# The deviations of a transformer layer's norms: from ScalarE's logarithm and exponential to GpSimd's power, with four slots in the first norm

**Trace summary.** How to read it: one execution, slowest core, us unless ns; L and a number is a source line. 1 busy time by engine, 2 the same in 40 slices (tenths; PEclk the granted TensorE clock), 3 DMA queues, 4 the chain that set the end, 5 groups by cost and what they waited for, 6 DMA issues and landing times.

```text
span 2577.9 us, 46759 instructions; the slowest of 8 cores (2569.4 to 2577.9 us)
## 1 busy us (share of the span) xinstructions
PE 2294.3 (89%) x16408; PEld 1131.5 (44%) x16408; DVE 1234.5 (48%) x1680; ACT 1416.4 (55%) x1755; POOL 413.1 (16%) x410
## 2 busy tenths in 40 slices
PE   3759989999888998999974799999987899999997
PEld 2325545554334444444433355555533444444443
DVE  4747756666425442222234466666654544222223
ACT  5319979999932333222216399999998233322221
POOL 5038800000003321111120000000000333101111
PEclk8879989999989999999986899999999899999999
DMA  8444430004411120111135120200050321011111
GB/s 186 70 141 135 129 67 18 18 17 79 107 74 67 66 74 33 43 48 54 53 84 154 29 41 17 41 18 18 18 115 1 131 74 67 33 42 50 50 57 66
DMA packets 61743, 166.63 MB, mean 65 GB/s; under 512 B 13522, under 2 KB 29906, under 8 KB 59604
## 3 DMA queue, kind: packets, MB, share of 16 engines
q1 hardware_dynamic: 51028, 119.60, 14.1%
q0 software_dynamic: 10496, 44.05, 8.5%
HBM read 130.04 MB, written 39.85 MB: 66 GB/s over the span
## 4 chain that ended last, share of the span: by engine, by line
PE 75%; DVE 8%; POOL 4%; issue 4%; DMA 3%; ACT 2%; SPq 2%; DVEq 0%; ACTq 0%; POOLq 0%
PE ps L441 40%; PE ps L539 25%; PE ps L527 8%; DMA arena<-x 2%; PE ps L445 2%; POOL arena L389 1%; DVE bnst L772 1%; POOL arena L387 1%; SPq L197 1%; DMA arena<-bexp 1%; SPq L215 1%; ACT arena L1019 1%; DVE arena L817 1%; POOL arena L396 0%; DMA arena<-wqkv_a 0%
## 5 line engine op out<-in xcount | busy, mean ns | idle before, releaser
L441 PE MATMUL ps<-arena 128*128 128x512 bf16 (+1 forms) x5392 | 1206.5, 382 | 55.1 <-DVEq L765 15.5
L1065 ACT ACTIVATE arena<-ps 128x1024 bf16<-128x1024 f32 x1024 | 997.9, 1025 | 167.4 <-PE ps L527 156.6
L539 PE MATMUL ps<-arena 64*128 64x512 bf16 (+1 forms) x7296 | 910.2, 359 | 32.5 <-DMA arena<-wqkv_a 12.6
L441 PEld LDWEIGHTS ps<-arena 128*128 128x128 bf16 x5392 | 497.0, 100 | 616.1 <-issue 100.6
L539 PEld LDWEIGHTS ps<-arena 64*128 64x128 bf16 x7296 | 393.6, 94 | 405.4 <-issue 262.3
L527 PE MATMUL ps<-arena 64*128 64x512 bf16 x2048 | 412.8, 385 | 48.5 <-DMA arena<-arena 28.3
L1011 ACT ACTIVATE rstd<-mv,cpool 128x1 f32<-128x1 f32 x128 | 37.4, 292 | 347.2 <-DVE mv L776 287.7
L895 DVE RECIPROCAL arena<-arena 128x512 f32<-128x512 f32 x64 | 214.6, 3353 | 7.0 <-DVE arena L890 0.5
L445 PE MATMUL ps<-identb,arena 128*128 128x128 bf16 x1024 | 87.5, 235 | 136.5 <-ACT arena L1040 94.8
L772 DVE BATCH_NORM_STATS2 bnst<-arena 128x6 f32<-128x512 f32 x256 | 164.7, 685 | 90.0 <-DMA arena<-x 45.5
L527 PEld LDWEIGHTS ps<-arena 64*128 64x128 bf16 x2048 | 122.1, 95 | 188.5 <-issue 127.4
(11 more groups left out here) (108 smaller groups left out, 1277.9 us busy)
## 6 DMA issues: line engine op xcount, KB each, us to landing
arena<-x SPq DMA_DIRECT2D x64, 512.0 KB, 4.1
arena<-arena SPq DMA_DIRECT2D x512, 32.0 KB, 1.9
xscr<-arena SPq DMA_DIRECT2D x32, 512.0 KB, 2.6
arena<-xscr SPq DMA_DIRECT2D x32, 512.0 KB, 3.7
out<-arena SPq DMA_DIRECT2D x32, 512.0 KB, 2.6
arena<-wqkv_a POOLq DMA_DIRECT2D x8, 1536.0 KB, 14.5
arena<-aexp POOLq DMA_DIRECT2D x32, 256.0 KB, 3.4
arena<-bexp POOLq DMA_DIRECT2D x32, 256.0 KB, 3.6
```

The source lines that it names most:

```text
L441: return t.matmul(out, lhsT, rhs, start=(c == 0), stop=(c == last), skip_group_check=True)
L539: i = t.matmul(banks[w], l_[hf * 64:hf * 64 + 64, :], r_[hf * 64:hf * 64 + 64, :], start=start, stop=stop, tile_position=(hf * 64, 0), ski ...
L1065: c.activation(out=bv(O_P + (k % 6) * 2048, 1024), in_=ps[:, b * 512:(b + 2) * 512], func=AF.Exp, scale=0.125).then_inc(sem["ex"], 1)
```

**Old kernel.**

| what | value |
|---|---|
| time, median of 3 runs (lowest to highest) | 2644.11 us (2596.38 to 2887.41) |
| the profiled execution's own time; its span | 2579.55 us; 2577.9 us |
| busy: PE, ACT, DVE, POOL | 89%, 55%, 48%, 16% of the span |
| chain that ended last, by engine | PE 75%, DVE 8%, POOL 4%, issue 4%, DMA 3%, ACT 2% |
| idle time of PE ahead of its transposes (L445) | 136.5 us, 94.8 of it behind the first norm's ACT L1040 |
| idle time of DVE ahead of its norm (L789) | 100.9 us, behind the deviation, ACT L1013 |
| idle time of PE between 870 and 1330 us behind DVE's norm (L789) | 4.5 us |
| ACT L1011, L1013, L1035 (logarithm, exponential, scaled mean) | 37.4, 26.0, 9.4 us busy; 292, 203, 294 ns each |

**Computes.**

```python
def _layernorm(x, axis=-1, eps=1e-5):
    m = jnp.mean(x, axis=axis, keepdims=True)
    v = jnp.var(x, axis=axis, keepdims=True)
    return (x - m) / jnp.sqrt(v + eps)

# x is (16, 2048, 1024) float32; two sequences of 2048 tokens per core
x = x + attn_a(_layernorm(x), w_q, w_k, w_v, w_o)        # 16 heads of 64, rotary tables, softmax
x = x + ffn(_layernorm(x), G1_R, G2_R, G1_I, G2_I, ...)  # 1024 x 1024 matrix M built from G1, G2
x = x + attn_b(_layernorm(x), Wqkv, bqkv, Wproj, bproj, gamma)  # one head of 1024, decay mask in 128-blocks
x = x + ffn(_layernorm(x), G1_R, G2_R, G1_I, G2_I, ...)
```

**Change tried.** GpSimd takes every deviation: it adds eps to the variance and raises the sum to the power of -0.5 (a constant column), each operation after a semaphore wait on the one before. In the first norm it also multiplies the negative mean by the deviation; VectorE's negated copy of the mean and ScalarE's three operations for each tile go. In the first norm mean, deviation and their product have four slots instead of two, so the statistics may run four tiles ahead of ScalarE's norm. GpSimd's part stands in its program where the diff shows it: in the first norm behind the weight loads, elsewhere between its bias additions.

```diff
--- before.py
+++ after.py
@@ -75,7 +75,7 @@
         return self.n.get(name, 0)
 
 
-SEMS = ("init", "bias", "xl0", "xl1", "xl2", "xl3", "xl4", "xl5", "xl6", "bn", "ag", "nmr", "sta", "stb", "lg", "rsa", "rsb", "nma", "nmb",
+SEMS = ("init", "bias", "xl0", "xl1", "xl2", "xl3", "xl4", "xl5", "xl6", "bn", "sta", "stb", "lg", "veps", "rsl", "rsa", "rsb", "nma", "nmb",
         "tpa", "tpb", "tea", "teb", "tabi", "tv", "pv", "freq", "tabg", "tabl", "wg0", "wg1", "pw0", "pw1", "pcm", "pcv",
         "wvps", "mqs", "bb", "bbv", "bbs", "colm", "colv", "rep", "bprow", "vf", "va", "vd", "qm", "rpm", "ro",
         "sh0", "sh1", "sm", "ex", "av", "rc", "hv", "hf", "yn", "yt", "mld0", "mld1", "mm", "mo", "ms", "vones", "wo", "wm", "wq", "wvp",
@@ -129,9 +129,8 @@
         fcol = sb("fcol", [128, 1])
         bnst = sb("bnst", [128, 4 * 12])
         mv = sb("mv", [128, 8])
-        nmean = sb("nmean", [128, 2])
-        nmr = sb("nmr", [128, 2])
-        rstd = sb("rstd", [128, 8])
+        nmr = sb("nmr", [128, 4])
+        rstd = sb("rstd", [128, 4])
         recb = sb("recb", [128, 2])
         dmat = sb("dmat", [128, 128])
         ps = es.enter_context(nc.psum_tensor("ps", [128, 4096], F32))
@@ -288,6 +287,25 @@
             def load_mat(off, src, name):
                 for h in range(4):
                     g_.dma_start(out=bv(off + h * 4096, 2048), in_=src[:, h * 2048:(h + 1) * 2048]).then_inc(sem[name], 16)
+
+            def deviation(ab, slot):
+
+                k, r = ab * 4 + slot * 2, ab * 2 + slot
+                a = "ab"[ab]
+                g_.wait_ge(sem["st" + a], n.up("st" + a))
+                g_.tensor_scalar(out=rstd[:, r:r + 1], in0=mv[:, k + 1:k + 2], scalar1=float(EPS), scalar2=None,
+                                 op0=ALU.add).then_inc(sem["veps"], 1)
+                g_.wait_ge(sem["veps"], n.up("veps"))
+                return g_.tensor_tensor(out=rstd[:, r:r + 1], in0=rstd[:, r:r + 1], in1=cpool[:, 2:3], op=ALU.pow)
+
+            def deviation1(i):
+
+                ab, slot = i % 4 // 2, i % 2
+                deviation(ab, slot).then_inc(sem["rsl"], 1)
+                g_.wait_ge(sem["rsl"], n.up("rsl"))
+                k, r = ab * 4 + slot * 2, ab * 2 + slot
+                g_.tensor_scalar(out=nmr[:, r:r + 1], in0=mv[:, k:k + 1], scalar1=-1.0, scalar2=rstd[:, r:r + 1],
+                                 op0=ALU.mult, op1=ALU.mult).then_inc(sem["rs" + "ab"[ab]], 1)
 
             def value_ones():
                 g_.memset(AP(ar, O_V // 2 + 64, [[ARENA // 2, 128], [192, 64], [1, 64]]), 1.0).then_inc(sem["vones"], 1)
@@ -354,6 +372,8 @@
                     load_mat(O_YQ, wv_b, "pw0")
                     load_mat(O_YQ + 16384, wp_b, "pw0")
                 load_group(1)
+                for i in range(NT):
+                    deviation1(i)
                 if q == 0:
                     g_.wait_ge(sem["dece"], 1)
                     g_.affine_select(dmat[:, :], dmat[:, :], [[1, 128]], ALU.is_ge, 0.0, base=0,
@@ -412,15 +432,18 @@
                 g_.wait_ge(sem["brow"], 32 * (q + 1))
                 for i in range(NT + 1):
                     if i < NT:
+                        deviation(0, i % 2).then_inc(sem["rsa"], 1)
                         x_ = fv(XSLOT[i % 4], 1024)
                         g_.wait_ge(sem["nma"], 48 * q + 16 + i + 1)
                         g_.tensor_tensor(out=x_, in0=x_, in1=browf, op=ALU.add).then_inc(sem["pa"], 1)
                     if i >= 1:
+                        deviation(1, (i - 1) % 2).then_inc(sem["rsb"], 1)
                         x_ = fv(XSLOT[(i - 1) % 4], 1024)
                         g_.wait_ge(sem["nmb"], 16 * q + i)
                         g_.tensor_tensor(out=x_, in0=x_, in1=browb, op=ALU.add).then_inc(sem["pb"], 1)
                 fence()
                 for i in range(NT):
+                    deviation(0, i % 2).then_inc(sem["rsa"], 1)
                     x_ = fv(XSLOTB[i % 5], 1024)
                     g_.wait_ge(sem["nma"], 48 * q + 32 + i + 1)
                     g_.tensor_tensor(out=x_, in0=x_, in1=browf, op=ALU.add).then_inc(sem["pa"], 1)
@@ -766,27 +789,21 @@
                 for k in ("fPE", "fACT"):
                     v.wait_ge(sem[k], stage[0])
 
-            def stats(x_, ab, slot, first=False):
+            def stats(x_, ab, slot):
 
                 for h in range(2):
                     v.bn_stats(out=bnst[:, ab * 24 + slot * 12 + h * 6:ab * 24 + slot * 12 + h * 6 + 6],
                                in_=x_[:, h * 512:(h + 1) * 512]).then_inc(sem["bn"], 1)
                 v.wait_ge(sem["bn"], n.up("bn", 2))
                 k = ab * 4 + slot * 2
-                i = v.bn_aggr(out=mv[:, k:k + 2], in_=bnst[:, ab * 24 + slot * 12:ab * 24 + slot * 12 + 12])
-                if first:
-
-                    i.then_inc(sem["ag"], 1)
-                    v.wait_ge(sem["ag"], n.up("ag"))
-                    i = v.tensor_scalar(out=nmean[:, slot:slot + 1], in0=mv[:, k:k + 1], scalar1=-1.0, scalar2=None, op0=ALU.mult)
-                i.then_inc(sem["sta" if ab == 0 else "stb"], 1)
+                v.bn_aggr(out=mv[:, k:k + 2], in_=bnst[:, ab * 24 + slot * 12:ab * 24 + slot * 12 + 12]).then_inc(sem["sta" if ab == 0 else "stb"], 1)
 
             def norm(x_, ab, slot, xh):
 
-                k = ab * 4 + slot * 2
+                k, r = ab * 4 + slot * 2, ab * 2 + slot
                 a = "ab"[ab]
                 v.wait_ge(sem["rs" + a], n.up("rs" + a))
-                v.tensor_scalar(out=bv(O_XH + xh * 2048, 1024), in0=x_, scalar1=mv[:, k:k + 1], scalar2=rstd[:, k + 1:k + 2],
+                v.tensor_scalar(out=bv(O_XH + xh * 2048, 1024), in0=x_, scalar1=mv[:, k:k + 1], scalar2=rstd[:, r:r + 1],
                                 op0=ALU.subtract, op1=ALU.mult).then_inc(sem["nm" + a], 1)
 
             def link(inst):
@@ -794,12 +811,12 @@
                 v.wait_ge(sem["tv"], n.up("tv"))
 
             def first_stats(q, i):
+
                 v.wait_ge(sem[f"xl{i % 7}"], 16 * n.up(f"xl{i % 7}"))
-
-                if i >= 2:
-                    v.wait_ge(sem["nma"], 48 * q + i - 1)
-                stats(fv(XSLOT1[i % 7], 1024), 0, i % 2, True)
-                n.up("rsa")
+                if i >= 4:
+                    v.wait_ge(sem["nma"], 48 * q + i - 3)
+                stats(fv(XSLOT1[i % 7], 1024), i % 4 // 2, i % 2)
+                n.up("rsa" if i % 4 < 2 else "rsb")
 
             def tables():
                 pos, ang, red, aux = tq_[0], tq_[1], tq_[2], tq_[3]
@@ -1003,15 +1020,6 @@
                 for k in ("fPE", "fDVE"):
                     c.wait_ge(sem[k], stage[0])
 
-            def deviation(ab, slot):
-
-                k = ab * 4 + slot * 2
-                a = "ab"[ab]
-                c.wait_ge(sem["st" + a], n.up("st" + a))
-                c.activation(out=rstd[:, k:k + 1], in_=mv[:, k + 1:k + 2], func=AF.Ln, bias=epsc).then_inc(sem["lg"], 1)
-                c.wait_ge(sem["lg"], n.up("lg"))
-                c.activation(out=rstd[:, k + 1:k + 2], in_=rstd[:, k:k + 1], func=AF.Exp, scale=-0.5).then_inc(sem["rs" + a], 1)
-
             def turn(ab, b, tile):
 
                 a = "ab"[ab]
@@ -1029,16 +1037,12 @@
 
                 for i in range(NT + 1):
                     if i < NT:
-                        slot = i % 2
-                        deviation(0, slot)
-                        c.wait_ge(sem["rsa"], n.at("sta"))
-                        c.activation(out=nmr[:, slot:slot + 1], in_=nmean[:, slot:slot + 1], func=AF.Copy,
-                                     scale=rstd[:, 2 * slot + 1:2 * slot + 2]).then_inc(sem["nmr"], 1)
-                        c.wait_ge(sem["nmr"], n.up("nmr"))
+                        r, rs = i % 4, "rs" + "ab"[i % 4 // 2]
+                        c.wait_ge(sem[rs], n.up(rs))
                         if i >= 2:
                             c.wait_ge(sem["tpa"], 48 * q + i - 1)
-                        c.activation(out=bv(O_XH + slot * 2048, 1024), in_=fv(XSLOT1[i % 7], 1024), func=AF.Identity,
-                                     scale=rstd[:, 2 * slot + 1:2 * slot + 2], bias=nmr[:, slot:slot + 1]).then_inc(sem["nma"], 1)
+                        c.activation(out=bv(O_XH + i % 2 * 2048, 1024), in_=fv(XSLOT1[i % 7], 1024), func=AF.Identity,
+                                     scale=rstd[:, r:r + 1], bias=nmr[:, r:r + 1]).then_inc(sem["nma"], 1)
                     if i >= 1:
                         turn(0, 4 + (i - 1) % 2, i - 1)
                     if i >= 4 and i % 2 == 0:
@@ -1076,10 +1080,6 @@
                         turn(0, 4, i - 1)
                     if i >= 2:
                         turn(1, 5, i - 2)
-                    if i < NT:
-                        deviation(0, i % 2)
-                    if 1 <= i <= NT:
-                        deviation(1, (i - 1) % 2)
                     if i >= 2:
                         c.wait_ge(sem["vm"], n.up("vm"))
```

(7 more changed lines are left out.)

**Predicted.** TensorE was taken to bound most of the kernel, so only the two first norms could move the end much; +22 - 13 - 2 = +7 us gave about 2600, lifted to 2608 us for upward spread, range 2578 to 2660.

**Outcome.** New time over old: 1.0096, so slower.

| | kernel before | changed kernel |
|---|---|---|
| median time beside each other | 2596.38 us (9 runs) | 2607.89 us (9 runs) |
| ratio to before, 95% interval | 1 | 1.0096 [1.0074, 1.0117] |
| span of the cores in the profiled execution | 2569.4 to 2577.9 us | 2589.9 to 2606.2 us |

The kernel became slower by about 1%, 25 us. (The 2644 us with which the prediction had to start came from three runs of which two were disturbed; undisturbed ones of the kernel before lie between 2580 and 2596 us, and the ratio is taken from undisturbed runs of both.)

What follows compares the result with a forecast made beforehand.

Steps and rivals of the forecast that it cites:

- The figure and the sum: Whole kernel: +22 - 13 - 2 = +7 us on 2579.6 and 2596, about 2600 us, lifted to 2608 for upward spread.
- The late start: First sequence's first norm: GpSimd free only at 55.8 us, tables begin about 23 us later, about +22 us.
- the step that failed: First sequence's first norm: tile 11's statistics need tile 7's norm, near 76 us, and end near 77.5.
- The gain in the second sequence: Second sequence's first norm: ScalarE's pair of tiles falls from 6.9 to about 5.1 us, 13 us less for 16 tiles.
- The other norms: Norms other than the two first ones: shorter waits give perhaps 2 us of gain.
- The strongest doubt: First sequence: TensorE's weight products absorb the tables' delay, only the gains remain, about 2580 us; no chance of its own given.

**Why the prediction's figure came out and its direction and sum did not.**

The main cause of the outcome: in the first sequence the first norm can begin only when GpSimd has worked off its chain for the rotary frequencies, a memset and nine weight loads, at 55.6 us. ScalarE's first norm moves from 14.2 to 58.5 us, VectorE's rotary tables wait behind the statistics of tile 11, and the first rotary product comes 38.2 us later. With that one norm put back on ScalarE, and everything else changed, the kernel takes 0.9952 [0.9935, 0.9968] of the time before, where the whole change takes 1.0096 [1.0074, 1.0117]. The second sequence's first norm, where GpSimd is free in time, gives back only 16 us.

**The figure and the sum.** 2608 us was forecast and 2607.9 measured, but that they agree is luck. The sum had +7 us, on times of 2580 and 2596 us, and the last 8 us were put on top for the upward spread of the times; read against the median of 2644 us that was given, 2608 us forecasts a faster kernel. Beside each other the changed kernel was slower by 25 us, not by 7: the two errors, in the starting time and in the sum, met in the figure.

**The late start: right in mechanism, mis-sized; here is the step that failed.** The prediction had GpSimd free at 55.8 us, tile 7's norm done near 76, tile 11's statistics right behind it near 77.5, and so 22 us lost until the first rotary product. GpSimd was free at 55.6 us and tile 7's norm was done at 75.9, but tile 11's statistics ended at 95.2 us on the same core, and 38.2 us were lost. The step that failed is that these statistics need tile 7's norm and nothing else: the wait for tile 11's own data stood in the sum at nothing. Its load alone took 26.18 us, from 67.31 to 93.49 us. There are seven slots for x; while no norm runs, none comes free, and from 30 to 56 us the DMA engines moved 25 GB/s where they had moved 169. The reloads begin at 59.8 us, just behind the 5.8 MB of weights that GpSimd had issued from 50.8 us on, and a tile of 512 KB took 24.4 us to land in the median. With the weight loads moved ahead of the chain, and GpSimd free no earlier, a tile landed in 5.1 us and the loss was 22.1 us, what the prediction had for the late start. The missing term is therefore 38.2 - 22.1 = 16 us of reloads that collide with the weight loads. The Trainium skill, "DMA: Bandwidth & Descriptors", section "Issuing engines are not separate DMA queues", says that loads issued by different engines run on the same 16 DMA engines and interleave; the trace agrees, with 71.3% and 29.8% of the engines' time on the two queues between 59 and 100 us.

**The gain in the second sequence: right, a little small.** 13 us were forecast from ScalarE's pairs of tiles, 6.9 us down to 5.1. The pair fell to 4.55 us and the stage from 58.0 to 42.0 us, a gain of 16. The logarithm, the exponential and the scaled mean had taken 1.12 us of ScalarE for each tile. The four slots alone don't give the gain: with them and all of ScalarE's operations kept, that stage takes 58.3 us. Whether it needs the slots as well is not shown.

**The other norms: wrong sign.** 2 us of gain were forecast from shorter waits. GpSimd's addition and power (0.22 and 0.57 us, with a wait between) take longer than ScalarE's logarithm and exponential (0.29 and 0.20 us), so VectorE waits 1.22 us for a deviation where it waited 1.05 (116.8 and 100.9 us for 96 norms). Little of it reaches the end: TensorE's own wait for these norms grew from 22.2 to 28.4 us, and behind the first norms each sequence became 1.3 us longer, less than the cores differ among themselves.

**The strongest doubt** of the prediction was that TensorE's weight products would absorb the delay. They don't, because they too stand behind the last tiles of the first norm. They moved with it, from an end at 133.4 us to one at 174.2 us, and VectorE's first rotary product, which waits for the tables' copies, came later in both kernels (143.2 and 182.6 us on the same cores).

The terms as measured are 38.2 + 1.3 - 16.0 + 1.3 = 24.8 us; they are differences between successive moments, so they add up to the median shift of the cores' ends by construction. What stays open are 3 to 4 us between the two sequences when the first norm of the first sequence alone was put back: the building of the FFN's matrix was 2.9 us longer in that run, and it scatters by more than that between cores.

**What to carry to other kernels.**

Before work is moved to an idle engine, look at when that engine is idle: GpSimd is busy for 16% of the span here, but a chain of dependent operations and loads holds it for the first 55 us, which is when the work was needed. A delay at the head of a ring of buffers can cost more than itself, since the ring's loads stop and here restarted into other loads; moving those other loads into the idle stretch gave back 16 of 38 us. And two halves of one change can be judged stage by stage: the same change gained 16 us in the second sequence, and keeping the old way in the one stage where the engine is late makes the kernel faster than before by 0.5%.

**What the runs showed of the hardware that was not expected.**

GpSimd's power of 128x1 took 0.57 us in the median and up to 1.14 us while VectorE made its tables. GpSimd's rows of the changed kernel:

```profile
106.00 1.13 POOL L299 TENSOR_TENSOR rstd<-rstd,cpool 128x1 f32<-128x1 f32 x1
107.30 0.72 POOL L307 TENSOR_SCALAR nmr<-mv,rstd 128x1 f32<-128x1 f32 x1 [0.17 <-POOL rstd L299]
```

and VectorE's at the same time:

```profile
105.86 0.69 DVE L834 SCALAR_TENSOR_TENSOR arena<-arena 128x512 f32<-128x512 f32 x1
106.66 0.43 DVE L833 TENSOR_SCALAR arena<-arena 128x512 f32<-128x512 f32 x1
107.19 0.69 DVE L834 SCALAR_TENSOR_TENSOR arena<-arena 128x512 f32<-128x512 f32 x1
```

The power ends at 107.13, 0.58 us after VectorE's operation with two inputs from SBUF ended at 106.55: it looks as if it had not begun before, and the product at 107.30 ends 0.14 us after the next such operation. The powers of the three tiles behind it end 0.57 to 0.58 us after such an operation too. The Trainium skill, "SBUF — State Buffer", section "SBUF: two separate sides", says that VectorE and GpSimd share a port pair, and that a VectorE operation with two inputs from SBUF or a GpSimd operation, whichever starts first, keeps it for the whole instruction. The rows of the operations with two inputs agree with it in their times; VectorE's operation with one input at 106.66 takes the 0.43 us that it takes elsewhere, and no run tested the lock by itself. The rotary tables, which set the end of this stretch, do not wait for these tiles' norms.
